# Four clumps of fp32 work per pair instead of eight in a DLRM tower, with two banks for transposes and one for products

### What is the reference?

```python
e = stack([tbl_f[ids[:, f]] for f in range(26)], axis=1)     # 2048 x 26 x 128, fp32
all_vecs = concatenate([dense[:, None, :], e], axis=1)       # 27 vectors per row
inter = einsum('bnd,bmd->bnm', all_vecs, all_vecs)[:, rows, cols]   # 351 pairs, n < m
h = concatenate([dense, inter, dense], axis=1)               # 607 columns
h = maximum(h @ W_top1 + b_top1, 0)                          # 512
h = maximum(h @ W_top2 + b_top2, 0)                          # 256
y = h @ W_top3                                               # 2048 x 1
```

### What does the change do?

A tile's fp32 work comes in two clumps instead of four: each has two groups of transposes, four of the eight pieces of products, and one copy at its end. Transposes alternate between two banks, and both halves of a tile's products use one bank. The fp32 dense part of some first-layer parts is put ahead of the fp32r products instead of behind. The step with ten chunks comes third in every pair from the third on, the split of a table has its high and low part as steps of their own, and the end of the list is in another order.

```diff
-THIRD = (2, PAIRS - 1)
-SELECTIONS += [(i, q) for i in range(2, PAIRS) for q in ([0, 1, 3, 2] if i in THIRD else [0, 1, 2, 3])]
+STEP_ORDER = [0, 1, 3, 2]
+SELECTIONS += [(i, q) for i in range(2, PAIRS) for q in STEP_ORDER]
...
+def dense_leads(unit, c):
+    return c == 2 if unit else c % 2 == 1
...
-def clump(t, g):
...
-    return before + [("group", t, g)] + mine + after
+def clump(t, h):
+    i, second = divmod(t, 2)
+    before, after = [], []
+    if t == 4:
+        before, after = [("hidden1", 0, 2 * h)], [("hidden1", 0, 2 * h + 1)]
+    elif t == 5 and h == 0:
+        before, after = [("hidden2", 0, 0)], [("hidden2", 0, 1)]
+    elif second and i >= 2:
+        before = [("hidden1", i - 1, 0)] * h
+        after = [("hidden2", i - 2, 1)] * (1 - h)
+    elif i >= 2:
+        before = [("hidden1", i - 2, 1 + 2 * h)]
+        after = [("hidden2", i - 2, 0)] if h else [("hidden1", i - 2, 2)]
+    return before + pair_of_groups(t, h, t - 1, h) + after
+
+def pair_of_groups(t, h, done, half):
+    first, second = products_of(done, (4 * half, 4 * half + 1)), products_of(done, (4 * half + 2, 4 * half + 3))
+    if done < 0:
+        return [("group", t, 2 * h), ("group", t, 2 * h + 1)]
+    return [("group", t, 2 * h)] + first + [("group", t, 2 * h + 1)] + second + [("copy", done, half)]
...
-    out = [("lead",)] + [("table", k) for k in range(3)]
...
+    out = [("lead",)] + [(part, k) for k in range(3) for part in ("table_hi", "table_lo")]
+    early = {at: [("table_hi", k)] for at, k in ((4, 3), (8, 4), (12, 5), (16, 6), (20, 7), (24, 8), (29, 9))}
+    early.update({at: [("table_lo", k)] for at, k in ((6, 3), (10, 4), (14, 5), (18, 6), (22, 7), (27, 8), (33, 9))})
+    for at, step in ((24, clump(0, 0)), (31, clump(0, 1))):
+        early[at] = early.get(at, []) + step
+    out += weave(chunks_of(0, 0) + chunks_of(1, 0) + chunks_of(0, 1) + chunks_of(1, 1) + chunks_of(0, 2) + chunks_of(0, 3),
+                 early) + [("w1",)]
+    out += weave(chunks_of(1, 2) + chunks_of(1, 3), {3: clump(1, 0), 18: clump(1, 1)})
     for i in range(2, PAIRS):
         t = 2 * i
+        first = {6: clump(t - 1, 0), 13: clump(t - 1, 1)}
+        second = {10: clump(t, 0), 17: clump(t, 1)}
         if i == 2:
-            first = {2 * g + 2: clump(2, g) for g in range(NGROUPS)}
-            first.update({2 * g + 10: clump(3, g) for g in range(NGROUPS)})
...
+            first = {3: clump(2, 0), 7: clump(2, 1), 11: clump(3, 0), 15: clump(3, 1)}
+            second.update({7 + k: [step] for k, step in enumerate(split_of(0))})
         else:
-            first = {at: clump(t - 1, g) for g, at in enumerate((3, 7, 11, 15))}
-            first.update({12 + k: [step] for k, step in enumerate(split_of(i - 2))})
-            second = {at: clump(t, g) for g, at in enumerate((2, 5, 8, 18))}
...
+            first.update({10 + k: [step] for k, step in enumerate(split_of(i - 2))})
...
-    out += split_of(unit) + [("hidden1", unit, 0), ("group", t, 2), ("hidden1", unit, 1), ("group", t, 3)]
-    out += [("hidden1", unit, 2)]
-    for g in range(NGROUPS):
-        out += products_of(t, (2 * g, 2 * g + 1)) + {1: [("copy", t, 0)], 3: [("copy", t, 1)]}.get(g, [])
-        out += [("dense", last, g + 1)] if g < 3 else []
...
+    out += split_of(unit) + [("group", t, 2), ("hidden1", unit, 0), ("group", t, 3)]
+    out += [("hidden1", unit, 1)] + products_of(t, (0, 1)) + [("dense", last, 2)] + products_of(t, (2, 3))
+    out += [("copy", t, 0), ("hidden1", unit, 2)] + products_of(t, (4, 5)) + [("dense", last, 3)]
+    out += products_of(t, (6, 7)) + [("copy", t, 1), ("hidden1", unit, 3), ("last_split", 0)]
...
-        bank_t = bank("bank_t")
-        bank_g = [bank(f"bank_g{k}") for k in range(2)]
+        bank_t = [bank(f"bank_t{k}") for k in range(2)]
+        bank_g = bank("bank_g")
...
-                if u >= 1:
-                    pe.wait_ge(s_t_act, u)
+                if u >= 2:
+                    pe.wait_ge(s_t_act, u - 1)
...
-                if piece % 4 == 0 and t >= 1:
-                    pe.wait_ge(s_g_act, 2 * t + h - 1)
-                    pe.wait_ge(s_g_dve, 2 * t + h - 1)
+                if piece % 4 == 0 and 2 * t + h >= 1:
+                    pe.wait_ge(s_g_act, 2 * t + h)
+                    pe.wait_ge(s_g_dve, 2 * t + h)
```

More of the change, by code:

```diff
@@ L72 @@
 LAST_USES = (PAIRS - 1) * UNIT_USES
-AFTER_GROUPS = LAST_USES - 1
+AFTER_GROUPS = (LAST_USES - 3, LAST_USES - 1)
 DENSE_SLOTS = 3
@@ L168, in plan @@
+    out += weave(chunks_of(1, 2) + chunks_of(1, 3), {3: clump(1, 0), 18: clump(1, 1)})
     for i in range(2, PAIRS):
         t = 2 * i
+        first = {6: clump(t - 1, 0), 13: clump(t - 1, 1)}
+        second = {10: clump(t, 0), 17: clump(t, 1)}
         if i == 2:
-            first = {2 * g + 2: clump(2, g) for g in range(NGROUPS)}
-            first.update({2 * g + 10: clump(3, g) for g in range(NGROUPS)})
-            second = {7 + k: [step] for k, step in enumerate(split_of(0))}
-            second.update({10: second.get(10, []) + clump(4, 0), 13: clump(4, 1), 16: clump(4, 2), 18: clump(4, 3)})
-        else:
-            first = {at: clump(t - 1, g) for g, at in enumerate((3, 7, 11, 15))}
-            first.update({12 + k: [step] for k, step in enumerate(split_of(i - 2))})
-            second = {at: clump(t, g) for g, at in enumerate((2, 5, 8, 18))}
@@ L187, in plan @@
+            second.update({7 + k: [step] for k, step in enumerate(split_of(0))})
+        else:
+            first.update({10 + k: [step] for k, step in enumerate(split_of(i - 2))})
         out += weave(chunks_of(i, 0) + chunks_of(i, 1), first)
-        out += weave(chunks_of(i, 3) + chunks_of(i, 2) if i in THIRD else chunks_of(i, 2) + chunks_of(i, 3), second)
+        out += weave(chunks_of(i, 3) + chunks_of(i, 2), second)
     t, unit = TILES - 1, last - 1
     out += [("group", t, 0)] + products_of(t - 1, (0, 1)) + [("hidden2", last - 2, 1)]
-    out += products_of(t - 1, (2, 3)) + [("copy", t - 1, 0), ("dense", last, 0)]
@@ L192, in plan @@
-    out += products_of(t - 1, (4, 5)) + [("group", t, 1)] + products_of(t - 1, (6, 7)) + [("copy", t - 1, 1)]
-    out += split_of(unit) + [("hidden1", unit, 0), ("group", t, 2), ("hidden1", unit, 1), ("group", t, 3)]
-    out += [("hidden1", unit, 2)]
-    for g in range(NGROUPS):
-        out += products_of(t, (2 * g, 2 * g + 1)) + {1: [("copy", t, 0)], 3: [("copy", t, 1)]}.get(g, [])
-        out += [("dense", last, g + 1)] if g < 3 else []
-    out += [("hidden1", unit, 3), ("last_split", 0), ("hidden2", unit, 0), ("hidden2", unit, 1), ("last_split", 1)]
+    out += products_of(t - 1, (2, 3)) + [("copy", t - 1, 0), ("group", t, 1), ("dense", last, 0)]
@@ new lines, in plan @@
+    out += products_of(t - 1, (4, 5)) + [("dense", last, 1)] + products_of(t - 1, (6, 7)) + [("copy", t - 1, 1)]
+    out += split_of(unit) + [("group", t, 2), ("hidden1", unit, 0), ("group", t, 3)]
+    out += [("hidden1", unit, 1)] + products_of(t, (0, 1)) + [("dense", last, 2)] + products_of(t, (2, 3))
+    out += [("copy", t, 0), ("hidden1", unit, 2)] + products_of(t, (4, 5)) + [("dense", last, 3)]
+    out += products_of(t, (6, 7)) + [("copy", t, 1), ("hidden1", unit, 3), ("last_split", 0)]
@@ L199, in plan @@
+    out += [("hidden2", unit, 0), ("hidden2", unit, 1), ("last_split", 1)]
     out += [("last_hidden1", 0), ("last_split", 2), ("last_hidden1", 1), ("last_hidden1", 2)]
@@ L305, in mlp_bank @@
         def mlp_bank(use):
-            if use == AFTER_GROUPS:
-                return bank_t
+            if use in AFTER_GROUPS:
+                return bank_t[0]
             return bank_m if use < LAST_USES else bank_s[(use - LAST_USES) % 4]
@@ L460, in group @@
                 for j in range(n):
-                    last = nc.tensor.transpose(bank_t[:, j * P:(j + 1) * P],
+                    last = nc.tensor.transpose(bank_t[g % 2][:, j * P:(j + 1) * P],
                                                gathered[:, t % 2, SLOT_OF_GROUP[g] + j, :], ident[:, :])
@@ L476, in multiply @@
                         b = h * 64 + j * GRAM_ROWS + r
-                        last = nc.tensor.matmul(bank_g[h][32 * j:32 * j + N_PER, r * N_PER:(r + 1) * N_PER],
+                        last = nc.tensor.matmul(bank_g[32 * j:32 * j + N_PER, r * N_PER:(r + 1) * N_PER],
                                                 vecs[:, t % VEC_SLOTS, b, 0:N_PER], vecs[:, t % VEC_SLOTS, b, 1:VECS],
@@ L483, in dense_part @@
             def dense_part(unit, c):
-                first = use_of(unit, c) >= LAST_USES
+                first = use_of(unit, c) >= LAST_USES or dense_leads(unit, c)
                 return nc.tensor.matmul(mlp_bank(use_of(unit, c))[:, 0:COLS], w1_dense[:, c * P:(c + 1) * P],
@@ L505, in hidden1_part @@
                         pe.wait_ge(s_w1_lo, 1)
-                if c > 0:
+                if use in AFTER_GROUPS:
+                    pe.wait_ge(s_t_act, TILES * NGROUPS)
+                elif c > 0:
```

(26 more changed lines are left out.)

### Where does the old version spend its time?

One profiled execution on the slowest core, in us unless ns is written; L12 is line 12 of the kernel. 1 busy time (PEld: TensorE's weight loads), 2 busy tenths in 40 slices (PEclk: granted clock), 3 DMA queues, 4 the chain that ended last, 5 costly groups with the idle time before them and its releaser, 6 DMA issues.

```text
span 380.0 us, 13890 instructions
## 1 busy us (share of the span) xinstructions
PE 345.6 (91%) x6144; PEld 311.6 (82%) x6144; DVE 213.0 (56%) x422; ACT 191.8 (50%) x324; POOL 270.6 (71%) x276
## 2 busy tenths in 40 slices
PE   0588889989889999999999999999999999997986
PEld 0588878878778989888997899888998899885766
DVE  2589789735464565465644576465644576434132
ACT  2254645647454566263555465362566464564521
POOL 5787777777777778777777777777877777773130
PEclk9999999998999999999999999999999999999899
DMA  7989745442443332334333432343433433321010
GB/s 218 249 203 273 215 109 143 142 86 68 116 103 97 77 106 72 99 103 109 79 71 98 115 110 72 83 120 85 100 70 98 114 81 93 74 69 39 15 22 1
DMA packets 23927, 39.88 MB, mean 105 GB/s; under 512 B 6602, under 2 KB 14906, under 8 KB 23868
## 3 DMA queue, kind: packets, MB, share of 16 engines
q0 software_dynamic: 8576, 16.89, 17.7%
q1 hardware_dynamic: 11260, 13.20, 14.0%
q10 hardware_dynamic: 4032, 8.91, 8.1%
HBM read 35.87 MB, written 0.01 MB: 94 GB/s over the span
## 4 chain that ended last, share of the span: by engine, by line
PE 79%; DMA 6%; DVE 6%; ACT 3%; SPq 3%; issue 2%; ACTq 0%; DVEq 0%
PE bank_s L446 40%; PE bank_g L477 13%; PE bank_m L496 8%; PE bank_t L461 7%; PE bank_m L538 5%; DMA products<-in_tbl 4%; PE bank_m L485 3%; SPq L330 2%; DVE lo L676 2%; DVE onehot L690 2%; ACT vecs L561 1%; ACT hi L561 1%; DMA vecs<-products 1%; PE bank_s L538 1%; PE bank_s L496 1%
## 5 line engine op out<-in xcount | busy, mean ns | idle before, releaser
L419 POOL DMA_INDIRECT gathered<-in_tbl,ids_all x256 | 262.8, 1027 | 79.8 <-issue 77.7
L446 PE MATMUL bank_s<-onehot,hi 125*128 125x256 f32 x656 | 176.5, 306 | 19.3 <-DVE lo L676 13.4
L446 PE MATMUL bank_s<-onehot,lo 125*128 125x256 f32 x656 | 164.8, 286 | 0.1
L690 DVE TENSOR_SCALAR onehot<-spread,row 125x768 fp32r<-125x768 int32 (+1 forms) x246 | 128.3, 556 | 63.8 <-PE bank_s L446 55.8
L446 PEld LDWEIGHTS bank_s<-onehot,hi 125*128 125x128 f32 x656 | 126.8, 193 | 27.4 <-issue 12.0
L446 PEld LDWEIGHTS bank_s<-onehot,lo 125*128 125x128 f32 x656 | 127.6, 195 | 0.4
L561 ACT ACTIVATE vecs<-bank_t 128x512 f32<-128x512 f32 x64 | 77.9, 1218 | 56.3 <-PE bank_t L461 47.6
L701 DVE COPY products<-bank_g 26x416 f32<-26x416 f32 x64 | 37.7, 589 | 57.2 <-PE bank_g L477 47.0
L477 PEld LDWEIGHTS bank_g<-vecs 128*26 128x26 f32 x4096 | 47.0, 104 | 23.5 <-issue 22.1
L477 PE MATMUL bank_g<-vecs 128*26 128x26 f32 x4096 | 58.6, 192 | 7.1 <-issue 5.0
L561 ACT ACTIVATE vecs<-bank_s 128x256 f32<-128x256 f32 (+1 forms) x112 | 48.4, 610 | 12.6 <-PE bank_s L446 12.2
(11 more groups left out here) (51 smaller groups left out, 178.3 us busy)
## 6 DMA issues: line engine op xcount, KB each, us to landing
spread<-in_ids_select ACTq DMA_DIRECT2D x20, 384.0 KB
gathered<-in_tbl,ids_all POOLq DMA_INDIRECT x256
products<-in_tbl SPq DMA_DIRECT2D x9, 448.0 KB
dense<-in_dense_t SPq DMA_DIRECT2D x8, 128.0 KB, 3.8
spread<-in_ids_select ACTq DMA_DIRECT2D x7, 128.0 KB
packed<-products SPq DMA_DIRECT2D x14, 64.0 KB
spread<-in_ids_select SPq DMA_DIRECT2D x2, 384.0 KB
products<-in_w_pairs SPq DMA_DIRECT2D x1, 768.0 KB, 4.7
```

The source lines that it names most:

```text
L419: pool.indirect_dma_start(out=gathered[:, t % 2, SLOT_OF_GROUP[g] + j, :], out_offset=None, in_=tables[f - 1][:, :], in_offset=bass.Indire ...
L446: last = nc.tensor.matmul(dst[:, at:at + COLS], part[0:SEL_P, c * D:(c + 1) * D], onehot[0:SEL_P, number % HOT_SLOTS, j * COLS:(j + 1) * C ...
L690: nc.vector.tensor_scalar(onehot[0:SEL_P, number % HOT_SLOTS, 0:n * COLS].rearrange("p (k b) -> p k b", k=n), ids_of(u, SEL_P), rows[0:SEL ...
```

### How fast was the old version?

| | |
|---|---|
| median of 3 runs | 383.57 us (381.69 to 384.06) |
| the profiled execution | 381.76 us, span 380.0 us |
| TensorE matmul busy | 345.6 us (91%) |
| GpSimd busy | 270.6 us (71%) |
| VectorE busy | 213.0 us (56%) |
| ScalarE busy | 191.8 us (50%) |
| mean granted TensorE clock | 0.991 |

### What did the forecast say?

TensorE, busy 91% of the span, was taken to bound the kernel through the steady pairs. From 383.6 us, 3.2 for borders and 1 for the start came off, tail nothing: 379.4 us, range 375 to 384.5 us.

### Did it help?

The kernel now needs 3.4% more time.

The changed kernel takes 395.54 us (median of 4 runs, 394.49 to 397.07) beside 382.63 us for the kernel before on the same chip: ratio 1.0342, 95% interval 1.0278 to 1.0405, so 3.4% slower. The forecast was 379.4 us, 1.1% faster.

A forecast was written before the change was run, and what follows sets the result against it.

The forecast's parts named there:

- the products themselves stay: In the steady pairs: products, 0.66 us in a clump, stay unchanged, as do transposes, selections and VectorE's copies.
- The saved borders: Between fp32 and fp32r work: four fewer in each of six steady pairs, 0.10 to 0.2 us each, say 3.2 us.
- The start: Low table parts two selections behind high parts spare VectorE waiting for ScalarE before one-hot builds: 1 of 5.3 us gained.
- the tail: At the end: 2.3 us packing wait stays; 0.5 us filled by transposes, about 0.5 us lost at the single bank; nothing.
- The forecast's own rival: At 24 clumps: longer fp32 bursts ending in VectorE copies cost 0.3 us each, about 386.5 us; over 1% slower 0.14.
- starved one-hot builds: On VectorE: copies ending longer fp32 bursts starve these builds, or small-product issue starves; 7 us over 24 clumps.

### Why was the prediction wrong?

- **The main cause: a merged clump issues more small product matmuls in one burst than TensorE gets through at full pace.** A forecast step held that the products themselves stay, at 0.66 us for each half of a merged clump's products, 64 matmul records. That step failed. In one merged clump of each steady pair (two tiles in the middle of the run) the second half took 3.1 to 3.7 us, with gaps that no semaphore explains; over the run these gaps grew from 5.0 to 11.5 us, and products cost 9.9 us a pair instead of 7.7. With the clumps cut in two again from the fourth pair on and all else as changed, the kernel took 378.51 us, 17 us less than the changed kernel's 395.54 us. With half as many product instructions (matmuls and their weight loads) for the same columns the gaps were 0.5 us, and the changed order took 369.5 us beside 370.4 us for the old order with the same products.
- **The price was read from the best case.** In the kernel before, 0.66 us was the fastest train of 64 product records. The eight of a pair took 7.7 us, 0.96 us each, and in three of four steady pairs one took 2.2 us, with "issue" gaps. So the trace before already showed products that do not keep their time.
- **The count of instructions in quick succession matters, not the array's work.** With half the instructions for the same columns, no half took over 0.8 us from its first product's start to its last one's; with 26 columns 16 of 64 took over 1.2 us. With a second-layer part of eight 256-column matmul records put between the two halves of the products, a second half that took 3.1 to 3.7 us took 0.8 to 1.3 us, though the array had no rest (the kernel took 391.53 us, as waits for one-hots grew from 5.0 to 8.4 us). Moving TensorE's instructions by 75 places, with waits ahead of the first one, left a stall of 3.75 us in the same clump. But the count in the burst alone does not decide: one merged clump of each pair ran both its halves in 0.66 us. What decides which clump stalls, and what in TensorE falls behind, stays open. The Trainium skill, "TensorE: Matmul & The Clock Gate", in the table at its head, gives the engine a queue of 64 instructions. No run here measures that depth or shows that this queue runs empty. A half that runs freely with a starved one behind it would agree with a short store of instructions that slower work refills; the clump that ran freely throughout does not follow from that alone.
- **The half clock came on top.** It was not in the forecast. In two of four steady pairs a stall of over 3.6 us was followed by a second-layer part at 1.2 GHz instead of 2.4, 3.2 us in place of 1.64 us; over the four pairs that is 0.8 us each. Not each stall brought it: one of 3.74 us was followed by a part of 1.65 us. With the second layer moved between the halves, none of these pairs showed it.
- **The saved borders, forecast at 2.4 to 4.8 us, came to nothing.** A border is a change from fp32 matmuls to fp32r ones. The selections did gain 0.4 us a pair, 0.10 us for each of four borders, as the trace before had it. But the second group of transposes behind products took 0.58 to 0.59 us instead of 0.53 us, and the first layer 4.7 us instead of 4.5 us a pair; together that took the 0.4 us back. A border between kinds of work was moved, not removed.
- **The start was about right, the tail not far off.** The first first-layer part began at 104.7 us instead of 105.4 us: 0.7 us gained where 1 us was forecast. From that of the seventh pair to the end it was 28.8 us after 30.3 us, but the pair ahead of it had taken in part of the tail's work and grew by 4.1 us, stalls included.
- **The forecast's own rival named the mechanism and had its size too small.** It was the way by which the kernel could become slower: starved issue of the small products, at 0.3 us for each of 24 clumps, about 386.5 us. Products and the half clock cost 3.0 us a pair, which is 0.75 us a clump, and there was no border gain to set against it. Its other half, starved one-hot builds, did not come in the steady pairs, where selections took 21.0 us after 21.4 us. Over the run those waits were 5.0 us after 5.3 us: less of them in the first 70 us, 2.9 us after 5.3 us, and 2.1 us new ones later.
- **The sum.** By the two profiled runs the changed kernel lost 14.6 us (394.6 less 380.0). The four steady pairs hold 12.0 us of it (from 143.3 to 314.8 us before, from 143.4 to 326.8 us after).

### What carries over to other kernels?

Count the instructions in a burst, and not only the columns, before merging trains of small matmuls. In this kernel 64 records of 26 columns take 0.66 us at best, and a second such train soon behind the first took up to 3.7 us. Work with few instructions and many columns between the two took most of that away, and so did half as many, wider matmuls. If a timeline shows the same matmuls at 0.66 us in one place and at over 2 us in another, with "issue" gaps and no semaphore, do not price them at the 0.66 us. A saved border is worth what the trace before shows only if the new order has no border of another kind inside.

### What was not expected of the hardware?

- The semaphore of the transposes came late in a stalled clump. ScalarE's store of the second group of the stalled clump began at 179.96 us, 2.0 us after TensorE went on to the products (177.96), with 1.66 us idle on a cause the profile calls remote; behind the first group ScalarE began its two copies 0.11 us after the products (176.82 after 176.71). In the stalled clumps of the four steady pairs this store began 1.5 to 3.2 us after the last transpose had started, in the four clumps that ran freely 0.31 us. So TensorE may fall behind with what it has to report as well as with what it is given; no run separates the two. ScalarE in the changed kernel's timeline:

```profile
176.82 0.46 ACT L567 ACTIVATE vecs<-dense 128x128 f32<-128x128 f32 x1 [2.96 <-PE bank_t L461]
177.06 1.24 ACT L567 ACTIVATE vecs<-bank_t 128x512 f32<-128x512 f32 x1
179.96 1.18 ACT L567 ACTIVATE vecs<-bank_t 128x512 f32<-128x512 f32 x1 [1.66 <-remote]
```

- A product matmul of 52 columns is far from twice as dear: half a clump with 32 records of them takes 0.50 us to the next start (251.30 to 251.80 in the timeline of the changed kernel with wide products), with 64 records of 26 columns 0.66 us. At this size the count of matmuls costs, not only the columns.
